# Layer-1 attention: the context matmuls of two quanta in one go

## The edit

In `attn`, contexts are emitted only when those of two quanta are waiting, and then both quanta's, eight matmuls in a row; every other quantum has scores alone. At the end of `side()` two contexts are left instead of one, so the pacer's total is one step of 6 larger. Matmuls, their operands and shapes are the same, and in number too.

```diff
@@ attn
         sc = tok(ct)
         if rows_due:
             row_sums()
-        if lag:
-            lag.pop()()
+
+        if len(lag) == 2:
+            lag.pop(0)()
+            lag.pop(0)()
         wk("s", sc)
@@ side
-        yield 6, lambda: lag.pop()()
+        yield 6, lambda: lag.pop(0)()
+        yield 6, lambda: lag.pop(0)()
         yield 6, row_sums
@@ pacing
-    SIDE_TOTAL = sum(sum(x[0] for x in prep(p)) for p in range(1, 8)) + 258 * 6
+    SIDE_TOTAL = sum(sum(x[0] for x in prep(p)) for p in range(1, 8)) + 259 * 6
```

## What the kernel has to compute

```python
q, k, v = heads(int_linear(xn, Wq, bq)), heads(int_linear(xn, Wk, bk)), heads(int_linear(xn, Wv, bv))
scores = einsum('bhqd,bhkd->bhqk', q, k) / sqrt(64)
probs  = softmax(scores, axis=-1)
ctx    = einsum('bhqk,bhkd->bqhd', probs, v)
# beside it, from the same xn:
h = silu(tlin(xn, w1, w1_s)) * tlin(xn, w2, w2_s)      # 1024 -> 4096
h = gelu(tlin(h, h1, h1_s)); h = gelu(tlin(h, h2, h2_s))  # 4096 -> 4096, twice
g = silu(tlin(h, w3, w3_s))                            # 4096 -> 1024
x = x + ctx * g
```

## Baseline

| what | value |
|---|---|
| time, median of 3 runs | 4656.99 us (4219.31, 4656.99, 4722.14) |
| the profiled execution | 4205.8 us; its slowest core spans 4204.2 us |
| TensorE busy | 3919.9 us, 93% |
| ScalarE busy | 2097.0 us, 50% |
| VectorE busy | 1634.2 us, 39% |
| DMA | 141 GB/s mean |
| chain that ended last | PE 76%, DMA 8%, ACT 8%, issue 4%, DVE 3% |

### One profiled run, no edit

The page is one execution under the profiler, slowest core; times in us unless marked ns, Lnnn a source line. Parts: engine busy times, 40 slices in busy tenths (PEclk is TensorE's granted clock), DMA queues, the critical chain, the costliest instruction groups (busy, mean ns, idle before and its releaser), DMA issues.

```text
span 4204.2 us, 55884 instructions; the slowest of 8 cores (4160.4 to 4204.2 us)
## 1 busy us (share of the span) xinstructions
PE 3919.9 (93%) x20362; PEld 1681.0 (40%) x20362; DVE 1634.2 (39%) x1775; ACT 2097.0 (50%) x2027; POOL 413.6 (10%) x684
## 2 busy tenths in 40 slices
PE   6799777799899999999999999999999999999999
PEld 3333232344444433344443344444344434433444
DVE  6485411002563435333244434424453342355421
ACT  4799757620450556443355554525654553467101
POOL 3000110101110000001100000020000002100000
PEclk9999988999899999999999999999999999999999
DMA  5466865845443349998433333343333334333794
GB/s 157 79 106 109 120 96 105 126 74 152 144 159 128 130 127 220 218 218 212 144 126 123 112 132 117 137 152 113 122 131 124 122 122 145 133 115 119 230 302 143
DMA packets 146591, 593.24 MB, mean 141 GB/s; under 512 B 22517, under 2 KB 49429, under 8 KB 102677
## 3 DMA queue, kind: packets, MB, share of 16 engines
q0 software_dynamic: 80960, 448.84, 41.5%
q1 hardware_dynamic: 65370, 140.83, 10.3%
HBM read 637.80 MB, written 120.63 MB: 180 GB/s over the span
## 4 chain that ended last, share of the span: by engine, by line
PE 76%; DMA 8%; ACT 8%; issue 4%; DVE 3%; DVEq 2%; POOL 0%; SPq 0%; ACTq 0%; POOLq 0%
PE psP L1697 37%; PE psP L1663 10%; PE psP L1719 5%; ACT pt L786 4%; PE psP L1465 3%; PE psP L1413 3%; PE psP L929 3%; PE psP L987 3%; PE psP L1291 2%; DMA w2s<-W 2%; PE psP L291 2%; DVEq L153 1%; PE psP L779 1%; PE psP L312 1%; DMA wsl<-h2wt 1%
## 5 line engine op out<-in xcount | busy, mean ns | idle before, releaser
L1697 PE MATMUL psP<-hB,wsl 128*128 128x512 bf16 x4096 | 923.3, 382 | 23.1 <-DMA wsl<-h2wt 14.2
L1697 PE MATMUL psP<-hA,wsl 128*128 128x512 bf16 x4096 | 928.8, 381 | 3.7 <-DVE nrm L1337 3.7
L1489 DVE TENSOR_TENSOR accs<-accs,pt 128x2048 f32<-128x2048 f32 x192 | 440.1, 2292 | 897.7 <-ACT pt L1480 897.6
L1697 PEld LDWEIGHTS psP<-hB,wsl 128*128 128x128 bf16 x4096 | 393.9, 98 | 524.5 <-issue 77.4
L1697 PEld LDWEIGHTS psP<-hA,wsl 128*128 128x128 bf16 x4096 | 389.4, 98 | 509.3 <-issue 67.8
L1480 ACT ACTIVATE pt<-psP,nbias 128x1024 bf16<-128x1024 f32 x512 | 542.6, 1111 | 93.6 <-PE psP L1465 86.7
L786 ACT ACTIVATE pt<-psP 128x2048 bf16<-128x2048 f32 x341 | 476.6, 1449 | 80.2 <-PE psP L779 76.4
L1663 PE MATMUL psP<-xn,wsl 128*128 128x512 bf16 x2048 | 452.0, 379 | 3.5 <-ACT sgt L1139 1.8
L1480 ACT ACT_TABLE_LOAD x200 | 256.6, 1283 | 355.8 <-PE psP L1465 338.0
L1704 ACT ACT_TABLE_LOAD x181 | 232.2, 1283 | 259.9 <-PE psP L1697 257.1
L1663 PEld LDWEIGHTS psP<-xn,wsl 128*128 128x128 bf16 x2048 | 199.1, 98 | 242.1 <-issue 7.6
(11 more groups left out here) (229 smaller groups left out, 3243.1 us busy)
## 6 DMA issues: line engine op xcount, KB each, us to landing
wsl<-h1b POOLq DMA_DIRECT2D x125, 1024.0 KB, 5.1
wsl<-h2b POOLq DMA_DIRECT2D x96, 1024.0 KB, 5.1
h1b<-h1wt POOLq DMA_DIRECT2D x32, 1024.0 KB, 11.1
wsl<-h2wt POOLq DMA_DIRECT2D x32, 1024.0 KB, 13.7
h2b<-wsl SPq DMA_DIRECT2D x32, 1024.0 KB, 13.3
wsl<-w1b POOLq DMA_DIRECT2D x96, 256.0 KB, 3.6
wsl<-w2b POOLq DMA_DIRECT2D x96, 256.0 KB, 4.1
wsl<-w3b POOLq DMA_DIRECT2D x24, 1024.0 KB, 5.3
```

The lines of the kernel that those rows point to most:

```text
L1489: VI(lambda v, a=a, sl=sl: v.tensor_tensor(accs[:], a[:], pt2[sl][:], OP.add))
L1697: emitter(lambda t, it=it, i=i, b=b, src=src: t.matmul(pb(b), wsl[i][:, it, :], src[:, it, :], start=(it == 0), stop=(it == 31)))
```

## Timing with the edit

New time over old: 0.9962, so close to no change.

| | kernel before | changed kernel |
|---|---|---|
| undisturbed timed runs, us | 4219.31, 4202.55, 4211.62 | 4196.96, 4194.69 |
| ratio of those | 1 | 0.9962 (95%: 0.9944 to 0.998) |
| the same pair, measured a second time | 1 | 0.9975 (0.9961 to 0.9989) |
| span of the profiled slowest core, us | 4204.2 | 4195.4 |
| TensorE busy there, us | 3919.9 | 3905.4 |

In many executions of either kernel the cores of one die were granted a lower clock and the time was some per cent longer (the medians over all five, 4219.31 and 4398.4 us, mix both kinds), so the ratios are of undisturbed runs alone. The change makes the kernel faster by 0.25 to 0.4%, 10 to 16 us of 4200. The prediction was 4202 us, 10 us less than its base of 4212.

A forecast was written before the change was run, and what follows sets the result against it. The prediction took TensorE to bound the stretch where layer-1 attention runs between FFN matmuls. From 4212 us it took off 96 x 0.1, about 10 us, for saved changes of kind: 4202 us, range 4172 to 4235.

The forecast's parts named there:

- base of 4212: Middle of the runs nearest the profile, 4205.8 and 4219.31 us, from which the predicted saving was taken off.
- TensorE bounds the stretch: Where layer-1 attention runs between FFN matmuls, TensorE is the limit, busy 388.92 to 395.50 of every 400 us.
- A change of kind costs 0.08 to 0.11 us: Each place where TensorE goes from one kind of matmul to another costs this, estimated from the timeline before.
- 32 of 128 couples keep their change: Row sums alone in a quantum without contexts keep the change; the other 96 save 0.1 us each, about 10 us.
- The waits stay as they are: Exponentials keep their timing against scores, later contexts find data ready, VectorE work and transfers stay; no time added for waits.
- The third buffer of exponentials is free in time: In attention, contexts run a quantum later and the third pt buffer is free in time; no cost counted.
- The strongest way to slower: Without contexts, TensorE waits for ScalarE's bank; if all 128 quanta paid 0.45 us, 58 us more, 4260 us; held unlikely.

## Review

### Why the prediction was right, and where it was not

**The cause of what TensorE saved is the changes of tiling that it no longer makes.** Scores use the array as 64x128, contexts and row sums as 128x64, the FFN as 128x128; the last matmul (512 columns) before a change takes 0.31 us to the next start where it takes 0.21 to 0.22 within a tiling. A quantum is one go of four score matmuls with its four contexts, a couple is two quanta. With the contexts of two quanta in one go there are 96 changes fewer (670 instead of 766 from the first score to the end), and TensorE's own time in that stretch, its waits taken off, fell by 10.2 and 13.8 us in two profiles (mean of 8 cores), 0.11 to 0.14 us for each change. In the other direction the price holds: with scores and contexts of a quantum in turn, two by two, 510 changes more cost 56.9 us, 0.11 each, and the profiled execution took 4264.06 us against 4197.78 to 4206.93 for the kernel before. With the one go cut in two and everything else left, own time was 29 to 32 us above the changed kernel's and the profiled execution took 4222.81 us. That the contexts merely come later is not the cause of that: with them a quantum later but still four at a time, own time was within 1 us of the kernel before. How much of the time as a whole the changes gave is less sure, as the last paragraph of this part says.

- *TensorE bounds the stretch, so its time is what counts.* Right. In the three windows of 400 us that were read it is busy 390 to 393 us after the change too.
- *A change of kind costs 0.08 to 0.11 us, read off the start-to-start times of the kernel before.* Right, a little low. Eight contexts in one go took 0.99 us against 2 x 0.555, so 0.12 us. The estimate took 0.224 us for a matmul, twelve FFN matmuls over 2.69 us, and in these the change at their end is already contained; within a tiling the step is 0.216.
- *32 of 128 couples keep their change because the row sums stay alone.* Right. Such a couple was 0.54 + 0.56 + 0.54 + 0.46 + 0.53 = 2.63 us; it is now 0.54 + 0.99 + 0.54 + 0.56 = 2.63 us. That left 96 x 0.1 = 10 us predicted, 96 x 0.12, about 12 us, by the start-to-start times.
- *The waits stay as they are.* This was the loose step. They rose from 62.1 to 69.1 and 68.1 us (mean of 8 cores), and in the changed kernel's two profiles the mean stretch from the first score to the end shrank by 3.3 and 7.8 us only, while the ratios of timed runs say 16 and 10.5 us (intervals of 8 to 24 and 5 to 16). Two kinds of wait rose most: those for the norm's reduction on VectorE, 7.6 before and 14.1 after, and those for the transfers of the weights of one FFN product (h2), from 17.3 to 24.0 and, in the second profile of the changed kernel, to 21.9; others fell a little. So a forecast of 10 us that leaves these waits out agrees with the timed gain in part by luck.
- *The third buffer of exponentials is free in time.* Right: no exponential is listed as waiting for a context matmul, before or after.
- *The strongest way to slower, waits behind ScalarE in quanta without contexts.* It did not come: the waits of the norm matmul fell from 7.5 to 2.0 us on the profiled core. The new waits for the norm came from VectorE's queue.

One of those in the kernel after, lines of VectorE and TensorE around 3003:

```profile
2998.70 3.36 DVE L1439 RECIPROCAL rcb<-psP 128x512 f32<-128x512 f32 x1 [2.47 <-PE psP L1433]
...
3002.21 0.75 DVE L1445 SCALAR_TENSOR_TENSOR cst<-cxf,scq_v,rcb 128x512 bf16<-128x512 f32 x1 [0.16 <-issue]
...
3003.06 2.29 DVE L1491 TENSOR_TENSOR accs<-pt,pt 128x2048 f32<-128x2048 bf16 x1
...
3005.27 0.68 DVE L1337 TENSOR_REDUCE nrm<-psP 128x1 f32<-128x512 f32 x1
...
3006.09 1.01 PE L1700 MATMUL psP<-hA,wsl 128*128 128x512 bf16 x2 [3.41 <-DVE nrm L1337]
```

The reciprocal of the row sums, its product and the running sum fill VectorE from 2998.70 to about 3005.3, almost without a gap; the reduction that frees the FFN's next bank stands behind them, and TensorE waits 3.41 us.

What stays open is how the whole gain of 10 to 16 us divides. The kernel with contexts a quantum later but no saved change measured 0.9986, with an interval up to 1.0, and had 4.4 us less of waits than the kernel before. Measured beside the changed kernel, its undisturbed runs took 4187.32 to 4200.53 us, mean 4195.6, against 4189.88 to 4192.69, mean 4191.0, and its profiled stretch was as long (2803.8 us) as that of the changed kernel's first profile. So the saved changes alone are seen clearly in TensorE's own time, and only as some 5 us, about twice the spread of that difference, in the time of a run; the changed kernel's waits, some 11 us above that kernel's, hide the rest. Most of the longer wait for the norm comes with the lateness and not with eight contexts in a row: it was 12.1 us with contexts later and four at a time. What makes the rest of the 11 us was not tested.

### What to carry to other kernels

Where small attention matmuls are strewn into a stream of full-array ones, count the changes of tiling as well as the matmuls: a change's price is read off start-to-start times, not busy times, and the weight loads that stop before a group count the changes. Put groups of one tiling side by side as long as their buffers allow it, here with no more memory than the three buffers of exponentials gave. Changes of 0.1 us on the bound engine came here with waits that moved by -12.5 to +7 us in sum, so sum named waits and the engine's own time apart, over all cores, before a small gain is put down to its cause.

### What the runs showed of the hardware

- A change of tiling costs 0.09 to 0.14 us of TensorE's time, at a granted clock of 0.98: 0.112 us over 506 to 510 changes between scores and contexts, 0.090 us over 275 when contexts were put between FFN matmuls of their own, 0.11 and 0.14 us over the 96 saved. The last matmul of 512 columns before a change takes 0.31 us to the next start, within a tiling 0.21 to 0.22, whether the operands change or not. The weight loads stop for 0.41 to 0.42 us at each; two groups of the same tiling with other weights and another source (row sums, then contexts) follow each other with no such stop.
- Waits took a good part of a cost back in one case and nothing in another: with the contexts as a step of their own, own time rose by 24.8 us and the waits fell by 12.5. With the two-by-two order the waits rose by 1.6 us and all of 56.9 us was paid.
